# The last batch of an attention stage taken out of its loop

### What is the reference?

```python
q = proj(hs, Wq, bq, S); k = proj(at, Wk, bk, T); v = proj(at, Wv, bv, T)
scores = einsum('bhsd,bhtd->bhst', q, k) / sqrt(HD)      # clipped to -50..50
scores = where(attend, scores, -10000.0)                 # clipped to -50..50 again
probs = softmax(scores); ctx = einsum('bhst,bhtd->bhsd', probs, v)
delta = rs * (ctx @ Wo.T + bo)                           # then a layer norm
```

### Which lines change?

The loop covers the first three batches, and the last batch stands behind it as code of its own on SyncE, TensorE, ScalarE and VectorE; its group numbers, and with them what its waits compare with, are constants. In this copy TensorE leaves out the projections of queries, keys and values for a following batch and the first scores of it, ScalarE and VectorE the copies of these, VectorE the split of a further context, and SyncE the transfers. The values of the second half of its own keys (`fill_values(1)`) stay. GpSimd's loop stays as it was.

```diff
--- before.py
+++ after.py
@@ -432,13 +432,15 @@
                 to_slots(0, 0, None)
                 load_ctx(1)
                 to_slots(1, 1, None)
-                with sp.Fori(0, BATCH) as b:
+                with sp.Fori(0, BATCH - 2) as b:
                     to_slots(2 * b + 2, 0, b + 1)
                     load_ctx(b + 2)
                     to_slots(2 * b + 3, 1, b + 1)
+                to_slots(2 * BATCH - 2, 0, BATCH - 1)
+                to_slots(2 * BATCH - 1, 1, BATCH - 1)
                 for half in range(2):
-                    sp.wait_ge(slots_in[half], 16 * COPIES * (BATCH + 1))
-                sp.wait_ge(ctx_in, 16 * (BATCH + 2))
+                    sp.wait_ge(slots_in[half], 16 * COPIES * BATCH)
+                sp.wait_ge(ctx_in, 16 * BATCH)
 
             @block.gpsimd
             def _(pool):
@@ -550,15 +552,17 @@
                 scores(0, 0)
                 pe.wait_ge(init, 5)
                 pe.wait_ge(probs_set, 2)
-                with pe.Fori(0, BATCH) as b:
+                def batch_steps(b, more):
                     for g in range(QUADS):
                         group, n = QUADS * b + g, 2 * b + g // 2 + 2
-                        batch = (b + 1) % BATCH
+                        batch = b + 1
+                        if not more and g == 1:
+                            pe.wait_ge(v_free, n)
                         for i in range(3):
                             pe.wait_ge(exp_done, 4 * group + i + 2)
                             scores(g, i + 1)
 
-                            if g % 2 == 1 and i == 0:
+                            if more and g % 2 == 1 and i == 0:
                                 if g == 1:
                                     pe.wait_ge(v_free, n)
                                 else:
@@ -576,18 +580,23 @@
                                 pe.wait_ge(proj_lo, 2 * n - 1)
                                 pe.wait_ge(v_free, n - 1)
                                 fill_values(1)
-                        if g % 2:
+                        if g % 2 and (more or g == 1):
                             pe.wait_ge(slots_in[1 - g // 2], 16 * COPIES * (b + 1 + g // 2))
-                        pe.wait_ge(exp_done, 4 * group + 5)
-                        scores((g + 1) % QUADS, 0)
+                        if more or g < QUADS - 1:
+                            pe.wait_ge(exp_done, 4 * group + 5)
+                            scores((g + 1) % QUADS, 0)
                         weigh(group, g, 1)
-                        if g % 2:
+                        if more and g % 2:
                             pe.wait_ge(proj_lo, 2 * n + 2)
                         else:
                             pe.wait_ge(turn_free, group + 1)
-                        if g == 3:
+                        if more and g == 3:
                             fill_values(0)
                         turn_outputs(group - 1)
+
+                with pe.Fori(0, BATCH - 1) as b:
+                    batch_steps(b, True)
+                batch_steps(BATCH - 1, False)
                 last = BATCH * QUADS - 1
                 weigh(last, QUADS - 1, 2)
                 weigh(last, QUADS - 1, 3)
@@ -622,11 +631,11 @@
                 act.wait_ge(small_in, 64)
                 high(0, 0)
                 high(1, 1)
-                with act.Fori(0, BATCH) as b:
+                def batch_steps(b, more):
                     for g in range(QUADS):
                         group, par = QUADS * b + g, g % 2
                         for i in range(KT):
-                            if i == 1 and g % 2 == 1:
+                            if more and i == 1 and g % 2 == 1:
                                 high(2 * b + g // 2 + 2, g // 2)
                             if i == 2:
                                 copy_outputs(group - 1, 1 - par)
@@ -634,6 +643,10 @@
                             act.wait_ge(pv_done, 4 * group + i + 1)
                             act.activation(probs[i][:, :, :], score[i % 2][:, :, :], ACT.Exp,
                                            scale=HD ** -0.5).then_inc(exp_done, 1)
+
+                with act.Fori(0, BATCH - 1) as b:
+                    batch_steps(b, True)
+                batch_steps(BATCH - 1, False)
                 last = BATCH * QUADS - 1
                 copy_outputs(last, last % 2)
 
@@ -710,19 +723,24 @@
                 step(dve.tensor_scalar(sh.rs[:, :], sh.rs[:, :], 0.0, 0.3, ALU.max, ALU.min))
                 step(dve.tensor_scalar(sh.rs_bo[:, :], sh.rows[:, ROWS["bo0"]:ROWS["bo0"] + D], sh.rs[:, 0:1],
                                        None, ALU.mult))
-                with dve.Fori(0, BATCH) as b:
+                def batch_steps(b, more):
                     for g in range(QUADS):
                         group, par = QUADS * b + g, g % 2
-                        if g % 2:
+                        if more and g % 2:
                             low(2 * b + g // 2 + 2, g // 2)
-                        if g == 3:
+                        if more and g == 3:
                             take_values(0, 2 * b + 3)
                         if g == 0:
                             take_values(1, 2 * b + 2)
-                            dve.wait_ge(ctx_in, 16 * b + 32)
-                            split(b + 1)
+                            if more:
+                                dve.wait_ge(ctx_in, 16 * b + 32)
+                                split(b + 1)
                         batch = b if g else (b + BATCH - 1) % BATCH
                         finish(group - 1, batch, (g - 1) % QUADS)
+
+                with dve.Fori(0, BATCH - 1) as b:
+                    batch_steps(b, True)
+                batch_steps(BATCH - 1, False)
                 last = BATCH * QUADS - 1
                 finish(last, BATCH - 1, QUADS - 1)
                 dve.wait_ge(turn_free, last + 3)
```

### What does the profiler show before the change?

The page is one execution under the profiler, slowest core; times in us unless marked ns, Lnnn a source line. Parts: engine busy times, 40 slices in busy tenths (PEclk is TensorE's granted clock), DMA queues, the critical chain, the costliest instruction groups (busy, mean ns, idle before and its releaser), DMA issues. The chain is left out here.

```text
span 1179.8 us, 24007 instructions
## 1 busy us (share of the span) xinstructions
PE 987.9 (84%) x8372; PEld 638.4 (54%) x8372; DVE 802.3 (68%) x1245; ACT 718.2 (61%) x1188; POOL 546.8 (46%) x607
## 2 busy tenths in 40 slices
PE   3799962789999998678449999999999996579994
PEld 3355541579999997456302333333333334368993
DVE  5222246348888874688989898898889833537875
ACT  3476724126777761356539898888888884315870
POOL 5477734500000005344167788878878885430005
PEclk9899986889999998799759999999999999689997
DMA  5766772415777752110000000000000000234883
GB/s 202 205 184 182 184 256 67 139 41 172 229 228 229 219 180 72 36 36 1 1 0 2 2 2 1 2 2 2 1 1 2 2 2 27 78 119 138 270 260 117
DMA packets 81917, 114.72 MB, mean 97 GB/s; under 512 B 9520, under 2 KB 52144, under 8 KB 81456
## 3 DMA queue, kind: packets, MB, share of 16 engines
q1 hardware_dynamic: 78192, 105.30, 29.8%
q0 software_dynamic: 3072, 8.39, 2.2%
q10 hardware_dynamic: 576, 0.01, 0.0%
HBM read 87.45 MB, written 26.21 MB: 96 GB/s over the span
## 5 line engine op out<-in xcount | busy, mean ns | idle before, releaser
L1790 ACT ACTIVATE exps<-score,k_scale 128x512 f32<-128x512 f32 x512 | 313.8, 688 | 34.6 <-PE score L1633 29.7
L1805 DVE TENSOR_REDUCE most_a<-look 128x2 f32<-128x1024 f32 x256 | 304.6, 1222 | 37.2 <-PE look L1596 29.5
L1762 POOL TENSOR_SCALAR rounded_a<-exps 128x1024 f16<-128x1024 f32 x172 | 180.1, 1047 | 47.3 <-ACT exps L1790 37.5
L1633 PE MATMUL score<-q_now_a,ki_stack 64*128 64x512 bf16 x512 | 159.4, 385 | 5.5 <-ACT exps L1790 5.5
L998 POOL DMA_INDIRECT xn_f<-expert_rows_out,place_f x16 | 15.9, 994 | 319.4 <-DMA expert_rows_out<-rows_out_f 315.1
L1596 PE MATMUL look<-k_stack,q_stack 64*128 64x512 bf16 x512 | 147.1, 403 | 14.2 <-DVE most_a L1805 9.5
L1645 PE MATMUL out<-exps,sum_col_a 128*32 128x256 f32 x2048 | 157.1, 386 | 0.6 <-ACT exps L1790 0.6
L1151 DVE TENSOR_TENSOR weights_lo_f<-weights_raw_f,weights_hi_f 128x768 fp32r<-128x768 f32 x113 | 108.2, 958 | 0.2
L485 POOL TENSOR_SCALAR probs<-probs,exp_max_now,exp_min 128x1024 f32<-128x1024 f32 x64 | 80.0, 1260 | 42.5 <-ACT probs L635 42.5
L1762 POOL TENSOR_SCALAR rows<-exps 128x1024 f16<-128x1024 f32 x84 | 88.0, 1047 | 19.7 <-ACT exps L1790 15.0
L1101 ACT ACTIVATE weights_hi_f<-weights_raw_f 128x768 fp32r<-128x768 f32 x113 | 94.7, 838 | 0.0
(11 more groups left out here) (338 smaller groups left out, 2416.8 us busy)
## 6 DMA issues: line engine op xcount, KB each, us to landing
weights_raw_f<-in_gu_f SPq DMA_DIRECT2D x125, 256.0 KB
weights_raw_f<-in_d_f SPq DMA_DIRECT2D x125, 128.0 KB
keys<-flat_k_halves SPq DMA_DIRECT2D x40, 256.0 KB, 4.7
rows_in_f<-expert_rows_in SPq DMA_DIRECT2D x34, 256.0 KB, 3.3
expert_rows_out<-rows_out_f SPq DMA_DIRECT2D x32, 256.0 KB, 3.2
flat_k_halves<-flat_k SPq DMA_DIRECT2D x20, 256.0 KB, 2.6
queries<-flat_q_halves SPq DMA_DIRECT2D x80, 64.0 KB, 2.3
expert_rows_in<-blank_o SPq DMA_DIRECT2D x1, 4608.0 KB, 15.4
```

Of the source, the lines that this page charges most:

```text
L1633: pe.matmul(score[n % SCORES][:, :], sh.ki_stack[rows, group % PAIRS, c * P:(c + 1) * P], q_now[group % 2][rows, :], start=True, stop=True ...
L1762: pool.tensor_scalar(rounded[step % ROUNDED][:, :, :], exps[step % EXPS][:, :, :], 1.0, -SHIFT if step // 2 % 2 else SHIFT, ALU.mult, ALU. ...
L1790: act.activation(exps[step % EXPS][:, h, :], score[(2 * step + h) % SCORES][:, :], ACT.Exp, scale=sh.k_scale[:, c, 2 * (group % PAIRS) + h ...
L1805: dve.tensor_reduce(most[n // UNITS % 2][:, n % UNITS // KT, :, n % KT], look[bank_of["look", n]][:, :, :], AX.X, ALU.max).then_inc(look_r ...
```

### How long did it take before?

| what | us |
|---|---|
| time, median of 3 runs | 1159.79 |
| lowest and highest run | 1156.76, 1160.38 |
| the profiled execution's span | 1179.8 |
| TensorE busy in the span | 987.9 (84%) |
| VectorE, ScalarE, GpSimd busy | 802.3, 718.2, 546.8 |
| stretch 123.5 to 155.0 (31.5 us): TensorE, ScalarE, GpSimd busy | 30.60, 20.49, 21.96 |
| share of the DMA engines busy in it | 0.67 |

### What was expected?

TensorE was taken as the busiest engine where the change acts, GpSimd's clip close behind. Savings of 6 + 1 + 3.7 = 10.7 us, plus up to half a microsecond from the clock, led to 1149 us, range 1143.5 to 1154.5.

### Did it help?

Run time went down by 0.77%.

| | before | after |
|---|---|---|
| time, median | 1159.94 us (4 runs) | 1149.75 us (4 runs) |
| lowest and highest run | 1156.76, 1160.38 | 1148.11, 1153.41 |
| ratio of the times | | 0.9923, 95% interval 0.9901 to 0.9945 |
| span of the profiled execution | 1179.8 | 1151.7 |
| instructions | 24007 | 23777 |

The kernel became 10.2 us faster, or 0.8%, where 1149 us had been forecast. The two spans differ by 28 us, and that is not the change: the profiled execution of the kernel before was a long one, 20 us over its median. From the start of the block behind the attention to the end of the span it took 1017.6 us; in the kernel after the same stretch took 997.8 us, and in the kernel of the first experiment, which does all of the old work, 996.1 us.

The account below looks back on a forecast made before the run.

Parts of the forecast that it names:

- TensorE as the path: Attention's last batch: TensorE busiest, GpSimd's clip close behind; unused query and key fills cost 2.8 and about 2.4 us.
- ScalarE's copies: Last batch: ScalarE also loses four copies; no separate size given.
- Values and scores: Last batch on TensorE: twelve narrower matmuls for unused values worth 1.5 us, one unused score step 0.5 us.
- The microsecond taken off: Last batch: part of 7 us of TensorE only uncovers the wait for exponentials and clips, so 6 us counted.
- Constants in the waits: Weightings in the last batch: copy knows its wait numbers beforehand; loads sat 5.1 us on issue, GpSimd's pace allows 1 us.
- The end of the block: Last heads to next block: without unused key copies 1.2 us estimated, so 3.7 of 4.9 us vanish.
- The sum: Whole change: 6 + 1 + 3.7 = 10.7 us saved.
- TensorE's clock: Gap before the next block: up to half a microsecond more if TensorE's clock falls less in the shorter gap.
- Fetching new code: Loop exit and last batch: engines stall over 11 us together fetching code, kernel about 1162 us; chance of slower 0.03.
- Later stages: Everything behind the attention block should simply move forward; no size of its own.

Follow-up runs that it names:

- the first experiment: Last batch copied behind the loop as in the change, but with all unused work and transfers kept, against the kernel before: 1158.58 us, ratio 1.0005.

### Why was the prediction right?

**The main cause.** The fourth pass of the loop did work for a batch that does not exist, and the block could end only when both its computing and its transfers were done. Leaving both out let the next block start 9.84 us earlier against a fixed mark, an issue of query transfers in the loop's third pass, and the kernel went from 1159.94 to 1149.75 us, ratio 0.9923 [0.9901, 0.9945]. The parts, by runs that put one of them back or took one alone: 4.22 us for two pairs of fills of queries and keys on TensorE, 0.9 for the values and first scores, 0.5 by the copy's code without a loop, and 4.3 for the wait between the last heads and the landing of unused key transfers.

**TensorE as the path: right, but the fills were priced too high.** The prediction put 2.8 and 2.4 us on the two pairs of fills, read as the distance from the first weight load to the next weighting, which was 2.77 us for the first and 2.42 for the second. With the 24 matmuls put back on TensorE alone, each pair cost 2.11 us, 4.22 together and not 5.2. The first distance held two gaps that are no price of the fill: 0.35 us that stands before every weighting, with or without a fill, and 0.30 us in which the fill of the keys waited for VectorE. 2.77 - 0.35 - 0.30 = 2.12. That ScalarE's copies were part of the price was a fair question; putting them back too changed nothing (the last heads at 33.87 us behind the mark in both).

**Values and scores: half of the price.** The prediction set 2 us of TensorE for them and took a microsecond off the whole for waits that would be uncovered. Putting them back cost 0.94 us, since the other half lay in time in which TensorE waits for the last clips. The microsecond taken off was thus right in size, and 7 - 1 = 6 us against 5.16 is the fills' error.

**Constants in the waits: the mechanism was wrong.** The prediction read 5.1 us on issue ahead of the weightings as the price of comparing with registers, because one weighting behind the loop had a gap of 0.17 us only, and counted 1 us. That one stood behind short transposes, and its gap was 0.17 us in the copied batch too. In the copy without a loop the gap was 0.36 to 0.37 us, as in the loop, and two further waits ahead of each pair of steps did not move it. What the code without a loop did bring, 0.47 us with all work kept, came for the most part from VectorE's write of the heads, which had stood idle for 0.30 us with its address in a register and had held up the keys' fill. That the term did little harm to the sum was luck: it was small.

**The end of the block: right, and somewhat larger.** The prediction estimated 1.2 us from the last heads to the next block and so 3.7 of 4.9 us saved; it was 0.6 us, so 4.3 us. With only the transfers left out, the next block started 4.7 us earlier than before and the time fell by a ratio of 0.9960, 4.6 us.

**The sum.** 6 + 1 + 3.7 = 10.7 us had been forecast, 5.1 + 0.5 + 4.3 = 9.9 came by the traces. Two terms too high and one too low met, so the sum is nearer than its terms. What the sum did not say is that its terms do not stand alone. With the computing left out and the transfers kept, the next block started only 2.0 us earlier, and the time did not move measurably (0.9996 [0.9977, 1.0016]). With the transfers left out and the computing kept it was 4.7 us. Together they bring 9.8 us, more than 6.7: the block ends with the later of two chains, and the chain of transfers shortened by less than the computing. Its flat copies took 4.2 us to land instead of 1.9. Leaving out the two context loads as well brought 0.92 us of the missing 2.7; where the rest comes from stays open, in part from that kernel's own order of transfers.

**TensorE's clock: a term of its own, not settled.** The prediction allowed up to half a microsecond for a clock that falls less in the shorter gap. The granted clock of the next block's start, first before, then after (busy us of the engines and instructions; the number ahead of the last two is the clock):

```profile
162.10:163.60 1.50, 1.44 (x7) 1.44 (x8) 0.00 (x0) 0.29 (x1) 1.50 (x2) 0.50 0.00 0
163.60:165.60 2.00, 2.00 (x11) 1.83 (x10) 1.38 (x2) 1.49 (x3) 2.00 (x1) 0.50 0.83 322
165.60:167.60 2.00, 2.00 (x11) 2.00 (x10) 1.38 (x2) 1.73 (x3) 1.50 (x1) 0.50 1.04 386
```

```profile
153.90:155.40 1.50, 1.45 (x7) 1.46 (x8) 0.00 (x0) 0.30 (x1) 1.50 (x2) 0.50 0.00 0
155.40:157.40 2.00, 1.87 (x11) 1.64 (x10) 1.38 (x2) 1.49 (x4) 2.00 (x1) 0.66 0.84 322
```

It fell to 0.50, the lower level of 1.2 GHz, in both, but came back sooner after the change, and VectorE's norm in that block began 10.31 us behind the block's start instead of 11.31. That would be 1.0 us on top of the 9.84. But the kernels that leave the unused transfers out, all with the same idle 1.16 or 1.17 us ahead of the block, spread from 9.59 to 11.32 us here, and in one that only adds waits, all met already, on TensorE, the clock stayed at 1.00. One trace of each does not show how much of it the change brings.

**Fetching new code, the strongest way to the other side: not seen.** The batch copied with all its work took 1.0005 [0.9996, 1.0015] of the time before, and with the other three passes written out too a pass took 28.36 instead of 28.75 us in the trace.

**Later stages: moved forward, as far as the traces can tell.** From the start of the next block to the end of the span it took 997.8 us with the change and 996.1 us with all work kept; over all traces but that of the kernel before it was 993.7 to 999.5 us. This scatter is why only intervals in the traces, and not the times, tell apart effects of a microsecond.

### What carries over to other kernels?

A pipelined loop that prepares the next pass pays for its last preparation twice, once on the engine that is the path and once where the block waits for the transfers; look at both, because either alone may leave the other chain in place. Price a piece of work by putting it back or by its matmuls' spacing, not by the distance to the next step of another kind, which also holds gaps that stay. And once the work is gone, read the tail again: here GpSimd's last clip of 1.19 us had become the end of the chain, and giving it to VectorE brought 0.6 us in the trace.

### What did the runs show of the hardware?

- A gap of 0.36 to 0.41 us between the weight loads of TensorE's score matmuls (128x128 weights) and weighting matmuls (128x32), in either order, that neither constants nor further satisfied waits changed; 0.17 us from transposes of 128 columns to a weighting, and none listed from scores to a fill, both with 128x128 weights.
- VectorE's write of the heads with its address from a register started 0.30 us after the one before it had ended in the first group of a pass and 0.13 to 0.15 us in the others; with a constant address it was 0.03 us.
- A GpSimd clip of 128x1024 took 2.23 instead of 1.19 us while VectorE subtracted two tiles of the same size (1.26 us). It stayed at 1.19 us where it overlapped VectorE's cast of such a tile by 0.58 us, or VectorE's own clip (0.81 us) by 0.24 us.
- From the last heads to the next block's first matmul it took 0.59 to 0.60 us in all ten kernels without unused transfers; with them it was 4.9 to 8.4 us.
- With the same idle 1.16 to 1.17 us of TensorE ahead of the next block, its granted clock there was 0.50 in the kernel after and 1.00 in one that only adds waits already met; the loads of the block's first 16 transposes took 3.08 and 1.73 us.
